# Attention on one core: weighted values of two pairs of key chunks issued back to back, behind the scores of two further pairs

**Trace summary.** The page is one execution under the profiler, slowest core; times in us unless marked ns, Lnnn a source line. Parts: engine busy times, 40 slices in busy tenths (PEclk is TensorE's granted clock), DMA queues, the critical chain, the costliest instruction groups (busy, mean ns, idle before and its releaser), DMA issues.

```text
span 3794.5 us, 49821 instructions
## 1 busy us (share of the span) xinstructions
PE 3514.0 (93%) x14622; PEld 1343.3 (35%) x14622; DVE 2690.3 (71%) x4002; ACT 1583.7 (42%) x1929; POOL 1977.4 (52%) x948
## 2 busy tenths in 40 slices
PE   5999999999999999999999999999999977768695
PEld 3333433343334333433343334333433323223245
DVE  6777577757775777677757775777577776996854
ACT  2444544454444444444444444444444443343250
POOL 1666366636663666366636663666366662451300
PEclk9999999999999999999999999999999989989897
DMA  2000000000000000000000000000000030000002
GB/s 106 1 0 0 1 0 0 0 0 0 0 0 0 1 0 0 1 1 0 0 1 0 0 0 0 0 0 0 0 1 0 0 46 0 0 0 9 0 1 89
DMA packets 6279, 24.33 MB, mean 6 GB/s; under 512 B 704, under 2 KB 2368, under 8 KB 4160
## 3 DMA queue, kind: packets, MB, share of 16 engines
q1 hardware_dynamic: 6208, 23.47, 2.1%
HBM read 15.08 MB, written 8.39 MB: 6 GB/s over the span
## 4 chain that ended last, share of the span: by engine, by line
PE 83%; DVE 7%; issue 6%; ACT 2%; DVEq 1%; DMA 0%; SPq 0%; ACTq 0%; POOL 0%; POOLq 0%
PE pvo L1531 26%; PE mx L1508 13%; PE st L1523 13%; PE st L1524 12%; PE misc L1554 3%; PE pvo L1489 2%; PE st L1473 2%; PE st L1635 2%; PE misc L1546 2%; PE misc L1539 1%; DVE arena L905 1%; PE mx L1784 1%; DVE arena L893 1%; DVE arena L1089 1%; PE mx L1745 1%
## 5 line engine op out<-in xcount | busy, mean ns | idle before, releaser
L643 ACT ACTIVATE arena<-st 128x1024 f32<-128x1024 f32 x1024 | 1047.9, 1023 | 1512.3 <-PE st L1524 1394.5
L564 POOL TENSOR_TENSOR arena<-arena 128x1024 f32<-128x1024 f32 x640 | 1504.1, 2350 | 330.5 <-ACT arena L643 324.2
L905 DVE TENSOR_REDUCE arena<-mx 128x1 f32<-128x512 f32 x2048 | 1351.6, 687 | 442.9 <-PE mx L1508 436.2
L1531 PE MATMUL pvo<-arena 128*64 128x512 f32 x4096 | 1108.0, 619 | 7.6 <-DVE arena L876 7.4
L1523 PE MATMUL st<-arena 128*128 (+1 forms) x2048 | 787.9, 385 | 5.6 <-ACT arena L627 5.6
L1524 PE MATMUL st<-arena 128*128 (+1 forms) x2048 | 784.2, 383 | 0.0
L1508 PE MATMUL mx<-arena 128*128 128x512 bf16 x2048 | 725.5, 386 | 20.8 <-DVE arena L905 19.2
L560 POOL TENSOR_TENSOR arena<-arena 128x1024 f32<-128x1024 f32 x64 | 150.4, 2350 | 699.2 <-ACT arena L643 699.2
L1508 PEld LDWEIGHTS mx<-arena 128*128 (+1 forms) x2048 | 179.6, 101 | 681.1 <-DVE arena L905 529.8
L1523 PEld LDWEIGHTS st<-arena 128*128 128x128 bf16 x2048 | 201.9, 99 | 469.1 <-issue 295.6
L926 DVE TENSOR_TENSOR arena<-arena 128x1024 f32<-128x1024 f32 x192 | 240.9, 1255 | 167.3 <-ACT arena L643 165.2
(11 more groups left out here) (248 smaller groups left out, 2501.3 us busy)
## 6 DMA issues: line engine op xcount, KB each, us to landing
X<-in_x SPq DMA_DIRECT2D x8, 1024.0 KB, 12.4
out<-X SPq DMA_DIRECT2D x8, 1024.0 KB, 9.2
arena<-in_rel_table SPq DMA_DIRECT2D x8, 364.5 KB, 19.2
arena<-in_w_qkv_t SPq DMA_DIRECT2D x1, 768.0 KB, 11.8
arena<-in_w_proj_t SPq DMA_DIRECT2D x3, 256.0 KB, 13.4
arena<-in_w_t SPq DMA_DIRECT2D x1, 768.0 KB, 4.5
arena<-in_w_out_t SPq DMA_DIRECT2D x1, 256.0 KB, 4.8
arena<-in_k_norm SPq DMA_DIRECT2D x1, 256.0 KB, 7.8
```

Source lines behind the costliest of these rows:

```text
L564: pool.tensor_tensor(acc_pool[:, :, :], acc_pool[:, :, :], prob[:, j % NBUF, :, :], ALU.add).then_inc(pool_sums, 1)
L643: act.activation(prob[:, j % NBUF, :, :], st[j % 2][:, :, :], ACT.Exp, scale=SCALE0).then_inc(exp_done, 1)
L905: dve.tensor_reduce(part_max[:, u % SUBS, u // SUBS:u // SUBS + 1], mx[u % 2][:, :], AX.X, ALU.max).then_inc(mx_free, 1)
L1531: last = pe.matmul(pvo[c * DH:(c + 1) * DH, :], v_sb[:, 2 * j + c, :], prob[:, j % NBUF, c, :], start=(j == 0), stop=(j == NPAIR - 1))
```

**Old kernel.**

| what | value |
|---|---|
| time, median of 3 runs | 3797.87 us (3793.78 to 3798.03) |
| span of the profiled execution | 3794.5 us |
| TensorE busy | 3514.0 us, 93% |
| VectorE busy | 2690.3 us, 71% |
| GpSimd busy | 1977.4 us, 52% |
| ScalarE busy | 1583.7 us, 42% |
| TensorE's share of the chain that ended last | 83% |
| weighted values (L1531) in that chain | 26% |

**Task.**

```python
def _L0_conv_ref(x, gn_scale, gn_bias, w_qkv, b_qkv, w_proj, b_proj):
    ...
    q, k, v = jnp.split(qkv_h, 3, axis=1)          # (b * NH, 64, 4096) each
    scale = 1.0 / np.sqrt(np.sqrt(ch)).astype(np.float32)
    w = jnp.einsum('bct,bcs->bts', q * scale, k * scale)
    w = jax.nn.softmax(w.astype(jnp.float32), axis=-1).astype(qkv.dtype)
    a = jnp.einsum('bts,bcs->bct', w, v).reshape(b, c, t)
    h = jnp.einsum('oc,bct->bot', w_proj, a) + b_proj[None, :, None]
    return (xf + h).reshape(b, c, *spatial)
```

**Modification.** The loop over the slots goes by twos. The scores of two pairs are issued, each with its units, and then the weighted values of the two pairs before, back to back. The order of the units moves with it: of the three units of a slot one stays ahead of the scores and the other two now both stand right behind them. The two last pairs of a step are finished behind the first two scores of the next step (before, it was the last pair, behind the first scores). Scores get a wait of their own for the exponential that read the same `st` tile, and ScalarE copies the output of the step before after its second exponential.

```diff
-                        if j == 0 and tail:
+                        if j == 1 and tail:
                             copy_out(g + (-1))
...
                     if tail:
+                        weighted_values(g_last, NPAIR - 2)
                         weighted_values(g_last, NPAIR - 1)
...
-                def scores(g, tb, j):
+                def scores(g, tb, j, tail):
 
                     cols = ds(tb * TB, TB)
+                    if tail or j >= 2:
+                        pe.wait_ge(exp_done, g * NPAIR + (j - 1))
                     for c in range(2):
...
                 def step(g, tb, tail, turn, norm=False):
                     pe.wait_ge(max_row_ready, g + 1)
-                    for j in range(NPAIR):
-                        units = SLOTS[j] if turn else []
-                        for u in units[0:1]:
-                            unit(g + 1, tb + 1, u)
-                        scores(g, tb, j)
-                        for u in units[1:2]:
-                            unit(g + 1, tb + 1, u)
-                        if j == 0 and tail:
+                    for first in range(0, NPAIR, 2):
+                        for j in (first, first + 1):
+                            units = SLOTS[j] if turn else []
+                            for u in units[0:1]:
+                                unit(g + 1, tb + 1, u)
+                            scores(g, tb, j, tail)
+                            for u in units[1:]:
+                                unit(g + 1, tb + 1, u)
+                            if tail and j == SUM_SLOT:
+                                turn_total(g + (-1))
+                            if tail and j == INV_SLOT:
+                                spread_inverse(g + (-1))
+                            if tail and j in PROJ_SLOTS:
+                                project(g + (-1), PROJ_SLOTS.index(j))
+                            if norm and j in PE_NORM_SLOTS:
+                                group_norm(1, PE_NORM_SLOTS.index(j))
+                            if turn and j == TURN_SLOT:
+                                if tail:
+                                    pe.wait_ge(y_added, g * KT + KT)
+                                turn_max(g + 1)
+                        if first == 0 and tail:
+                            weighted_values(g + (-1), NPAIR - 2)
                             weighted_values(g + (-1), NPAIR - 1)
-                        if j == 1:
+                        if first == 2:
                             pe.wait_ge(o_copied, g + 1)
-                        if j >= 1:
-                            weighted_values(g, j - 1)
-                        for u in units[2:]:
-                            unit(g + 1, tb + 1, u)
...
+                        if first >= 2:
+                            weighted_values(g, first - 2)
+                            weighted_values(g, first - 1)
...
                 def tail_alone(g):
+                    weighted_values(g, NPAIR - 2)
                     weighted_values(g, NPAIR - 1)
```

**After the run.** Change in run time: +3.1%.

The changed kernel takes 3916.57 us (median of 4 runs, 3910.38 to 3918.21) against 3797.95 us before (median of 4 runs): 1.0311 times as long, with a 95% interval of 1.0299 to 1.0324. All of it lies in the attention layer: ScalarE's last copy of that layer's output starts at 3063.8 us in the trace of before and at 3179.2 us in that of after, 115.4 us later, while the two spans differ by 114.1 us.

A forecast was written before the change was run, and what follows sets the result against it. The prediction took TensorE to run without a gap in the steps with units. From 3798 us, new waits add 235 and savings take off 116: 3917 us, predicted as 3915 us, between 3840 and 3985.

The forecast's parts named there:

- The gain of the pairing: At the weighted values in the steps: issued by twos, eight fewer entries of about 0.25 us, at most 2.0 us per step.
- The wait of the third unit: In four two-slot turns from slot 4 on: the third unit needs the first's reduction, a new wait of about 0.8 us.
- The wait at the step's start: Slot 1's third unit is asked for earlier while VectorE still adds the last pair and folds sums: estimated 1.0 us.
- The count of steps: Waits of 4.2 us a step were counted in the 56 steps with units, 235 us, against a gain of 112 us.
- The steps without units: In these 8 steps GpSimd's 2.35 us per pair sets the pace for twelve slots, so only some 4 us are gained.
- The strongest other way: VectorE's reductions run early enough to hide the new waits, only saved entries count: about 3685 us; chance 0.12 of faster.
- the slack: Scores and exponentials in the steps have slack: four buffers, and an exponential takes half a slot; no loss was put on them.

**Why the prediction was right.**

A unit is one of the 32 matmuls per step for the next row maximum, written to one of two tiles that VectorE then reduces. A steady step is one in the middle of a head (48 of the 64), and a turn is one pass of the changed loop, two slots.

- **The main cause.** The loss comes from units that stand three in a row with only two tiles to write to. The third waits for VectorE's 0.69 us reduction of the first: it starts 0.73 us late in four of a step's turns, and 1.19 us late at the step's start. That is 4.13 us per steady step, where the paired weighted values give back about 2.0; the step went from 42.20 to 44.29 us. With the same units, reductions and pairing, but the units placed so that hardly any waits, the kernel took 3706.65 us instead of 3916.57. With three units in a row and no pairing it took 4070.25 us against 3797 before.
- **The gain of the pairing** was predicted at 0.25 us per saved entry into the weighted values, eight a step, 2.0 us in all. The trace shows about 0.245, and with the waits out of the way a steady step is 2.10 us shorter than before. What is paid is the way in and out of a group of these matmuls, once per group whether it holds four instructions or eight.
- **The wait of the third unit** was predicted at 0.8 us, from a chain of matmul, reduction and release, and is 0.73. With the reduction halved to 0.43 us it shrank to 0.46, by as much as the reduction did. So it is the reduction's time, and not a fixed delay, that TensorE waits for.
- **The wait at the step's start** was predicted at 1.0 us and is 1.19: VectorE adds the last pair and folds the sums before it gets to the first unit. With this unit alone moved behind the weighted values the kernel took 3859.22 us, 57 us less than the change, 45 of them in the steady steps.
- **The count of steps.** A loss of 2.2 us was put on each of the 48 steady steps and on the first step of each of the 8 heads. The steady steps lost 99 us in all instead of 106. A first step has no fold to wait for, but no total to turn either, so the third unit in a row waits six times there, 0.73 us each: 4.4 us, where 4.2 were forecast.
- **The steps without units** (the last of each head) were forecast to save only some 4 us in all, because GpSimd's 2.35 us per pair would set their pace. That step of the prediction was wrong: TensorE runs through all but one of these steps without a gap, and two slots of it took 3.70 us instead of 3.96, about 2 us a step. Part of this is lost again, for a reason that the prediction doesn't name: the wait for the next head's weights at the end of the step grew from 1.04 to 2.30 us in six of the heads. All steps of a head (from ScalarE's copy of the row maximum in prepare, the stage ahead of a head's steps, to the first matmul of the next prepare) took 346.5 us instead of 332.5, mean of seven heads; the forecast of 7 x 2.2 less 0.5 makes 14.9, measured is 14.0.
- **Luck.** That the forecast of 3915 us came within 2 us of 3916.57 is luck in part: the steady steps cost 7 us less than forecast, and the prepares, for which the prediction has no term, cost 6 us more, while TensorE spent 106 us of the layer at 1.2 GHz instead of 78. The range of 3840 to 3985 would have held all of this.
- **The strongest other way**, that the reductions run early enough to hide the waits (3685 us), did not come true for the order of the change. With the same units spread so that they hardly wait the kernel came near it, 3706.65 us: the steady steps gave 101 us against the kernel before, and the other steps and the prepares took some 11 of them back.
- **What the slack was worth.** Four buffers, two score tiles and the exponentials held, as predicted: the kernel with the spread units keeps the pairing, the scores' own wait and the late copy of the output, and it is 2.3% faster than before.

**What to carry to other kernels.**

When an order of issue is changed for one stream of matmuls, check the streams woven into it: with two tiles, the third piece in a row waited for the consumer's full time (here 0.39 for the matmul, 0.69 for the reduction and about 0.1 around them), however low that consumer's average load is (VectorE 71% busy before). Lay out both engines' queues together: moving a unit away from its neighbours only moved the wait where VectorE had another 0.68 us operation between two reductions. And price a switch of matmul shape from the gaps between starts, then count how often it is entered: here the gain was real, and lost only to the new neighbours.

**What the runs showed of the hardware.**

What is paid at the weighted values goes with the shape of the matmul, as far as these rows tell, and not with float32. A projection, float32 over the full 128 columns, loses nothing between two units (TensorE before):

```profile
1703.89 0.39 PE L1508 MATMUL mx<-arena 128*128 128x512 bf16 x1
1704.12 1.02 PE L1554 MATMUL misc<-arena 128*128 128x512 f32 x2
1704.98 0.38 PE L1508 MATMUL mx<-arena 128*128 128x512 bf16 x1
```

Unit to unit takes 1.09 us, where 0.215 for the unit and 0.43 for each of the projection's two instructions make 1.08. The four instructions of one pair's weighted values, whose weights have 64 columns, would fit into the same time, for in the trace's records they start two and two, 0.007 us apart, and the couples inside a group of eight 0.42 to 0.47 us apart. But from unit to unit they take 1.32 us. The Trainium skill says in TensorEngine Tiling (Array Packing), section Key Properties, that a change of tiling mode drains TensorE, while another tile of the same mode does not. The trace agrees in where the time is paid: about 0.245 us per entry and exit, and no further loss inside a group, although each pair's two matmuls go to different halves of the output. That it is a drain which takes this time, no row shows. In the trace's records the weights of a group's first instruction, and of the unit behind the group, are loaded only as that matmul starts; inside a group, and behind the projection, the next weights are loaded about 0.43 us ahead. Whether the late load is part of the same loss, no run took apart.

Not expected: in the kernel before, a subtraction of four columns on VectorE takes 2.0 us on average.

```profile
L916 DVE TENSOR_TENSOR arena<-arena 128x4 bf16<-128x4 f32 x64 | 128.4, 2006 | 2.2
```

The traces show what goes with it. The 56 of the 64 that start while an operation of GpSimd runs take 2.27 us and end 0.04 us behind that operation; the 8 that start while GpSimd is idle take 0.18 us. After the change 62 of the 64 start outside such an operation, 54 of them less than 0.02 us ahead of one, and take 0.18 us; the other two take 2.3. TensorE does not wait for the result in the steps. VectorE's pair sums behave alike at the end of a head: 1.23 us alone, and 2.17 or 3.25 us where they start well inside an operation of GpSimd, each ending 1.08 us behind it. No run moved GpSimd's work away to test it.
